# Moving work from VectorE to ScalarE and GpSimd, and the causal mask from TensorE to GpSimd, in a two-layer attention and expert kernel

## The chip, the core and the metric

The kernel runs on one NeuronCore of a Trainium2 chip. The metric is the time of one execution on the device in microseconds (us), the median over runs; lower is better. Engines are named as the profile names them: PE is TensorE (PEld its weight loads), DVE is VectorE, ACT is ScalarE, POOL is GpSimd, SP is the engine that issues most of the transfers.

## What is computed

Eight sequences of 512 tokens of width 128 go through one layer that has two parts, each behind a layer norm and each added to its input:

```python
x = x + attn(layernorm(x))        # 16 heads of width 8, full softmax, projection, residual inside
x = x + ffn(layernorm(x))
# attn: zn = layernorm(z)*scale + bias; q,k,v = zn @ w_qkv; softmax(q k^T / sqrt(8)) v @ w_proj + b + z
# ffn:  h = rms(x)*n1; q = rms_head(h wq^T), k = rms_head(h wk^T), v = h wv^T
#       causal softmax attention, @ wo^T, first 32 columns set to 0; x = x + that
#       xf = rms(x)*n2; softmax router over 4 experts, the best 2 renormalised
#       out = sum_e wts[:, e] * expert_e(xf), first 32 columns set to 0; x = x + out
```

The experts are small networks of width 256 with GELU or SiLU between their products (`e0` two products, `e1` gated, `e2` four in a row, `e3` three).

## The kernel before

A sequence is four blocks (`BLOCKS`) of 128 tokens; activations lie with tokens on the partitions. The program calls the full attention "layer 0" and the causal one "layer 1". Attention number n works in one of two sets of buffers, and the attentions follow each other as (0,0), (1,0), (0,1), (2,0), (1,1), ... (sequence, layer), so that layer 0 of a sequence lies beside layer 1 of the one before.

One attention goes like this. `norm_t` transposes the normalised tokens on PE, `qk` and `v` project them. q and k are written as sums of three bf16 parts each ("prepared"): `part1` (DVE lines 835 and 837) and `part2` (lines 842 to 850) make the parts, `parts_in_rows` on ACT (683 to 685) and POOL (608 to 610) copies them into `q_tok` and `k_tok`, and 12 transposing DMAs turn these into `q_t` and `k_t`. In layer 1 `head_rms` (802 to 824) normalises each head first. Then come 64 `score` tiles (PE line 1026 into one of three PSUM banks called `small`; DVE line 859 takes the row maximum of each). In layer 1 line 1029 adds the causal mask to a tile by one more product, identity times a matrix of -1e30 above the diagonal. The negated maximum goes into the rows of `q_tok` (`max_rows`, POOL 618 and 620, PE 1040, ACT 690), so that a second product, `shifted` (PE 1053, two banks called `wide`), gives scores that have the maximum already taken off, keys on the partitions; layer 1 again adds a mask by a product of 128 columns (1056). ACT line 699 takes the exponential into `probs`, a ring of four steps, and `values` (PE 1071) multiplies it by v and a column of ones, in one PSUM bank `pv`. ACT copies that out (709), PE transposes it (`group_out`), DVE divides (869, 871).

Beside the attentions stand five norms per sequence (`stats` and `apply` with w = 0 to 4; lines 767, 770, 786, 789 on DVE, the reciprocal root on POOL, 588), where w = 3 and 4 are the rms norms ahead of layer 1 and of the experts; the router (`route`); eight products of experts (`expert`, PE 1115, ACT 731, DVE 942 for the gate); and `down`, four times per sequence, the last products of all experts for 128 tokens (PE 1127), which DVE weights and adds to `x1` in four dependent instructions (950).

The order on every engine is fixed ahead of time. `Plan` lists tasks per engine with a cost each, what they wait for and which PSUM bank they take; `Plan.run` starts tasks one after the other by rank: the longest way to the end by these costs, plus a number of the task's name in `FIRST`, less `SWITCH` for an ACT function of another table. A `score` or `shifted` on PE gets `FEED` added if the engine it feeds would run dry within `AHEAD` us. Each engine then executes its list in order and waits on semaphores.

Of the kernel before, what the change touches and what calls it, by code (L numbers as in the profile page):

```python
# [6 lines left out]
ALU = mybir.AluOpType  # L7
# [6 lines left out]
P = 128  # L14
# [31 lines left out]
AHEAD = 0.2  # L46
FEED = {"dve": 100.0, "act": 0.0}
# [28 lines left out]
SHIFT = {"pe": ((0.45,) * 4, (0.55, 0.44, 0.33, 0.22)), "act": ((0.97,) * 4, (0.97, 0.76, 0.58, 0.38))}  # L76
# [3 lines left out]
class Plan:  # L80
# [14 lines left out]
    def tasks(self):  # L95
        do = self.do
        for s in range(SEQS):
# [9 lines left out]
            for w in range(5):  # L107
                source = (("sp", ("load", s)), ("dve", ("apply", s, 0)), ("dve", ("project", s, 0)), ("dve", ("apply", s, 2)),
                          ("dve", ("project", s, 1)))[w]
                do("dve", ("stats", s, w), 1.5, source, chain("apply", w))  # L110
                do("pool", ("stats", s, w), 2.2 if w >= 3 else 1.5, ("dve", ("stats", s, w)))
                taken = (past("pool", "res1", s), past("pe", "norm_t", s, 0), past("pool", "project", s, 1, back=2),
                         past("pe", "norm_t", s, 1), past("pe", "norm_t", s, 2))[w]
                do("dve", ("apply", s, w), 1.2, ("pool", ("stats", s, w)), taken,
                   past("dve", "apply", s, 4, back=2) if w == 2 else None)
            do("pool", ("res1", s), 2.6, ("dve", ("apply", s, 1)), chain("stats", 2))
            for w in range(3):
                task = ("norm_t", s, w)
                do("pe", task, 0.45, ("dve", ("apply", s, (1, 3, 4)[w])), take="small")
# [13 lines left out]
            do("dve", ("route", s, 1), 3.2, ("act", ("route", s, 0)), past("dve", "down", s, BLOCKS - 1))  # L133
            needs = {4: 2, 5: 3, 6: 4}
            for u, cost in enumerate((1.82, 1.82, 1.82, 0.91, 3.5, 1.82, 3.5, 1.82)):
# [4 lines left out]
                else:  # L140
                    do("act", task, 0.6 if u == 3 else 1.0, ("pe", task), past("pe", "down", s, BLOCKS - 1), give=task, table="gelu")
            for k in range(BLOCKS):
                task = ("down", s, k)
                do("pe", task, 1.85, ("dve", ("expert", s, 1)), *(("act", ("expert", s, u)) for u in (5, 6, 7)),
                   ("pe", ("down", s, k - 1)) if k else None, ("pool", ("project", s, 1)), ("dve", ("route", s, 1)), take="small")
                do("dve", task, 1.5, ("pe", task), ("pool", ("project", s, 1)), ("dve", ("route", s, 1)),
                   ("dve", ("down", s, k - 1)) if k else None, give=task)
            do("sp", ("store", s), 0.5, ("dve", ("down", s, BLOCKS - 1)))

    def preparation(self, s, layer, past):  # L150
# [11 lines left out]
        do("act", ("qk", s, layer), 1.0, ("pe", ("qk", s, layer)), prior("dve", "part1"), give=("qk", s, layer))  # L162
# [3 lines left out]
        if layer:  # L166
            for n, cost in enumerate((2.8, 3.4, 2.6)):
                do("dve", ("head_rms", s, n), cost, ready, prior("pool", "parts_in_rows"), prior("dve", "part2"))
                ready = ("dve", ("head_rms", s, n))
        do("dve", ("part1", s, layer), 2.0, ready, prior("act", "parts_in_rows"), prior("pool", "parts_in_rows"), prior("dve", "part2"))  # L170
        do("dve", ("part2", s, layer), 1.6, ("dve", ("part1", s, layer)), same_set("sp", "rows", 1),
           same_set("pe", "max_rows", GROUPS - 1))
        do("act", ("parts_in_rows", s, layer), 2.7, ("dve", ("part2", s, layer)))
        do("pool", ("parts_in_rows", s, layer), 4.7, ("dve", ("part2", s, layer)), prior("sp", "rows", 2))
# [4 lines left out]
    def attention(self, s, layer, past):  # L179
# [17 lines left out]
        for i in range(STEPS):  # L197
# [9 lines left out]
            task = ("values", s, layer, i)  # L207
            do("pe", task, VALUES[layer][kb], ("act", ("shifted", s, layer, i, 0)), ("act", ("shifted", s, layer, i, 1)),
# [14 lines left out]
    def run(self):  # L223
# [16 lines left out]

        banks = {"wide": [0.0] * 2, "small": [0.0] * SMALL}
# [9 lines left out]
        while done < len(self.parts):  # L251
            began = False
            for name in LAG:
# [3 lines left out]
                for key, time in ready[name].items():  # L257
# [3 lines left out]
                    rank = way[key] - (SWITCH if kind and kind != table else 0.0) + FIRST.get(key[1][0], 0.0)  # L261
# [37 lines left out]
SWITCH = 3.0  # L299
FIRST = {'score': 1, 'route': -202, 'parts_in_rows': 25, 'load': 0, 'expert': -201, 'norm_t': 84, 'res1': -40, 'shifted': -44, 'part2': 44, 'down': 45, 'values': -198, 'max_rows': 23, 'qk': 79, 'head_rms': -10, 'rows': -100, 'project': 75, 'v': 4, 'stats': 11, 'group_out': 2}  # L300
# [9 lines left out]
def program(nc, t, out):  # L310
    with ExitStack() as ctx:
# [9 lines left out]

        room = sb("room", [P, 5 * 2 * TOKENS])
# [10 lines left out]
        h_e3d = hid["h_e3"][:, 0, :]  # L333
        wt = sb("wt", [P, NWT, P])
# [4 lines left out]
        qk_w = sb("qk_w", [P, 2, HD])  # L339
# [4 lines left out]
        mask_kq = sb("mask_kq", [P, P], BF16)  # L344
# [72 lines left out]
        n_ready = [sem(f"n_ready{i}") for i in range(3)]  # L417
        res1_ready = sem("res1_ready")
        u_ready = sem("u_ready")
        sum_ready = sem("sum_ready")  # L420
        parts_ready = [sem(f"parts_ready{i}") for i in range(2)]
# [4 lines left out]
        kt_landed = [sem(f"kt_landed{i}") for i in range(2)]  # L426
        max_ready = [sem(f"max_ready{i}") for i in range(2)]
        logits_ready = sem("logits_ready")
# [3 lines left out]
        plan = Plan()  # L432

# [27 lines left out]

        def flat(a):
            return a.rearrange("p a n -> p (a n)")
# [7 lines left out]
        def _(sp):  # L471
# [26 lines left out]
            for name, s, *args in plan.order["sp"]:  # L498
# [24 lines left out]
                elif name == "store":  # L523

                    freed(sp, ("down", s, BLOCKS - 1))
# [4 lines left out]
        def _(pool):  # L530
# [10 lines left out]
            for i, value in enumerate((LN_EPS, RMS_EPS, -0.5)):  # L541
# [8 lines left out]
            nc.gpsimd.affine_select(out=mask_f[:, 1, :], in_=mask_f[:, 1, :], compare_op=ALU.is_ge, fill=MASKED,  # L550
                                    base=0, pattern=[[1, P]], channel_multiplier=-1)
# [603 lines left out]
```

## Time and profile before

| what | us |
|---|---|
| median of 3 runs (1178.34 to 1179.4) | 1178.36 |
| the profiled execution | 1176.64 |
| its span, first to last instruction | 1174.9 |
| PE busy | 1046.8 (89%), 7224 matmuls |
| PE weight loads busy | 532.6 (45%) |
| DVE busy | 880.1 (75%), 2167 instructions |
| ACT busy | 695.9 (59%), 860 |
| POOL busy | 214.1 (18%), 389 |
| share of PE in the chain that ended last | 67% (DVE 12%, issue 9%, ACT 7%, POOL 1%) |

Matmuls are pipelined: the row of one lasts until its result is written, while the next begins earlier. So a busy PE in the table is not one at its peak, and what a product costs PE is read from the distance between two starts.

### The profile page before, as it was taken

The numbers are of one execution on the slowest core, as the hardware profiler recorded it, in microseconds if no ns is written. First come the engines' busy times: TensorE is split into PE (matmuls) and PEld (weight loads), VectorE is DVE, ScalarE is ACT, GpSimd is POOL, SyncE is SP. The second block draws the span as 40 slices with busy tenths as digits, with TensorE's granted clock in tenths as the row PEclk, the third lists the DMA queues.
The fourth block names the chain that finished last, engine by engine and source line by source line (L and its number), as shares of the span: only waits on it lengthen the run. The fifth ranks groups of instructions, "written<-read, shape, count | busy, mean of one in ns | idle before, by whom it ended". The sixth has DMA issues, their size and how long they took to land.

```text
span 1174.9 us, 20203 instructions
## 1 busy us (share of the span) xinstructions
PE 1046.8 (89%) x7224; PEld 532.6 (45%) x7346; DVE 880.1 (75%) x2167; ACT 695.9 (59%) x860; POOL 214.1 (18%) x389
## 2 busy tenths in 40 slices
PE   2489869888999899989999899988999999989997
PEld 1323324433454455434554455433464435546554
DVE  2398987898789877897778877888768874687633
ACT  1247647447864766557665677545756783574644
POOL 7310221202321111220220211220110230110100
PEclk9579979989999999999999999999999999999999
DMA  3470027306070415006060233205042005050000
GB/s 87 88 136 1 10 43 116 68 1 108 2 118 1 84 34 98 21 1 108 11 118 1 46 64 67 61 1 108 1 73 47 1 11 107 1 100 19 2 1 18
DMA packets 215376, 58.15 MB, mean 49 GB/s; under 512 B 203881, under 2 KB 215278, under 8 KB 215278
## 3 DMA queue, kind: packets, MB, share of 16 engines
q1 hardware_dynamic: 215278, 56.85, 26.4%
q8 instruction: 60, 0.98, 0.3%
q14 instruction: 38, 0.31, 0.1%
HBM read 4.40 MB, written 2.10 MB: 6 GB/s over the span
## 4 chain that ended last, share of the span: by engine, by line
PE 67%; DVE 12%; issue 9%; ACT 7%; POOL 1%; DVEq 1%; SPq 1%; POOLq 0%; DMA 0%; another core or an unknown queue 0%; ACTq 0%
PE pv L1071 14%; PE small L1026 12%; PE wide L1053 12%; PE wide L1115 11%; DVE neg_max L859 6%; PE small L1127 4%; PE small L978 3%; ACT probs L699 3%; PE wide L1000 3%; PE small L1029 2%; PE small L1040 2%; PE wide L1056 2%; DVEq L753 1%; ACT q_t L690 1%; PE small L1010 1%
## 5 line engine op out<-in xcount | busy, mean ns | idle before, releaser
L859 DVE TENSOR_REDUCE neg_max<-small 128x1 f32<-128x512 f32 (+3 forms) x1024 | 545.5, 582 | 119.2 <-PE small L1029 64.7
L699 ACT ACTIVATE probs<-wide 128x1024 f32<-128x1024 f32 (+3 forms) x512 | 421.1, 865 | 167.7 <-PE wide L1053 70.9
L1026 PE MATMUL small<-k_t,q_t 128*128 128x512 bf16 (+3 forms) x932 | 291.1, 352 | 41.3 <-DVE neg_max L859 33.7
L1053 PE MATMUL wide<-q_t,k_t 128*128 128x512 bf16 (+3 forms) x994 | 263.6, 342 | 14.1 <-ACT probs L699 8.0
L1071 PE MATMUL pv<-probs,v_one 128*32 128x512 f32 (+3 forms) x2048 | 229.6, 525 | 3.9 <-ACT probs L699 2.6
L1026 PEld LDWEIGHTS small<-k_t,q_t 128*128 128x128 bf16 x1024 | 96.6, 99 | 250.7 <-DVE neg_max L859 97.7
L1053 PEld LDWEIGHTS wide<-q_t,k_t 128*128 128x128 bf16 x1024 | 93.0, 98 | 108.7 <-ACT probs L699 45.9
L618 POOL CAST q_tok<-neg_max 128x16 bf16<-128x16 f32 x64 | 17.6, 276 | 524.9 <-DVE neg_max L859 524.9
L1029 PE MATMUL small<-mask_qk,id_b 128*128 128x128 bf16 x512 | 106.1, 220 | 2.1 <-issue 0.2
L690 ACT ACTIVATE q_t<-small 128x1024 bf16<-128x1024 bf16 x64 | 65.4, 1023 | 66.3 <-PE small L1040 66.2
L1056 PE MATMUL wide<-mask_kq,id_b 128*128 128x128 bf16 x512 | 100.3, 220 | 0.4
L731 ACT ACTIVATE room<-wide 128x1024 f32<-128x1024 f32 x48 | 49.2, 1024 | 82.0 <-PE wide L1115 71.2
L1115 PE MATMUL wide<-room,wt 128*128 128x512 f32 x160 | 73.9, 600 | 5.8 <-ACT room L731 5.8
L1071 PEld LDWEIGHTS pv<-probs,v_one 128*32 128x32 f32 x2048 | 42.1, 108 | 72.8 <-issue 63.0
L1115 PE MATMUL wide<-n_t,wt 128*128 128x512 f32 x144 | 68.4, 602 | 0.6 <-ACT probs L699 0.4
L950 DVE SCALAR_TENSOR_TENSOR x<-small,wts,x 128x96 f32<-128x96 f32 x128 | 40.6, 317 | 29.7 <-PE small L1127 21.2
L1127 PE MATMUL small<-wt,room 128*128 128x96 f32 x512 | 61.2, 276 | 1.8 <-ACT room L731 1.8
L1127 PEld LDWEIGHTS small<-wt,room 128*128 128x128 f32 x512 | 58.8, 192 | 6.8 <-issue 3.4
L1029 PEld LDWEIGHTS small<-mask_qk,id_b 128*128 128x128 bf16 x512 | 50.4, 98 | 13.1 <-issue 4.8
L1056 PEld LDWEIGHTS wide<-mask_kq,id_b 128*128 128x128 bf16 x512 | 50.4, 98 | 7.1
L709 ACT ACTIVATE o_t<-pv 128x512 f32<-128x512 f32 x64 | 38.5, 601 | 19.3 <-PE pv L1071 15.7
L1115 PEld LDWEIGHTS wide<-room,wt 128*128 128x128 f32 x160 | 28.8, 190 | 42.2 <-issue 32.0
(136 smaller groups left out, 1034.0 us busy)
## 6 DMA issues: line engine op xcount, KB each, us to landing
x<-in_L_attn_z_dram SPq DMA_DIRECT2D x8, 256.0 KB, 2.9
k_t<-k_tok SPq DMA_TRANSPOSE x128, 3.4
out_dram<-x SPq DMA_DIRECT2D x8, 256.0 KB, 2.3
q_t<-q_tok SPq DMA_TRANSPOSE x64, 3.4
room<-in_L_ffn_e_l_dram SPq DMA_DIRECT2D x2, 256.0 KB
room<-in_L_ffn_e_up_dram SPq DMA_DIRECT2D x2, 128.0 KB
room<-in_L_ffn_e_w_dram SPq DMA_DIRECT2D x2, 128.0 KB
room<-in_L_ffn_e_l_dram SPq DMA_DIRECT2D x2, 128.0 KB
```

Of the source, the lines that this page charges most:

```text
L690: nc.scalar.activation(flat(q_t[SET[s, layer]][:, 2 * g:2 * g + 2, :]), bank[:, :].bitcast(BF16), ACT.Copy).then_inc(free, 1)
L699: nc.scalar.activation(probs[:, step % RING, 2 * half:2 * half + 2, c0:], bank[:, :, c0:], ACT.Exp).then_inc(free, 1)
L731: ins = nc.scalar.activation(hid[target], bank[:, :, :], fn)
L859: ins = nc.vector.tensor_reduce(neg_max[:, SET[s, layer], qb, h:h + 1], bank[:, 0:width], AX.X, ALU.max, negate=True)
L950: ins = nc.vector.scalar_tensor_tensor(out=x1[s % X1][:, k, KEPT:], in0=bank[:, OUTC * e:OUTC * (e + 1)], scalar=wts[:, k, e:e + 1], in1=x ...
L1026: ins = nc.tensor.matmul(bank[:, 0:width], q_t[SET[s, layer]][:, h // 2, P * qb:P * (qb + 1)], k_t[SET[s, layer]][:, h % 2, h // 2, 0:widt ...
L1029: ins = nc.tensor.matmul(bank[:, P * qb:width], id_b[:, :], mask_qk[:, :], start=False, stop=True)
L1053: ins = nc.tensor.matmul(bank[:, k, c0:], k_t[SET[s, layer]][:, k, pair, P * kb:P * (kb + 1)], q_t[SET[s, layer]][:, pair, c0:], start=Tru ...
L1056: ins = nc.tensor.matmul(bank[:, k, c0:c0 + P], id_b[:, :], mask_kq[:, :], start=False, stop=True)
L1071: ins = nc.tensor.matmul(pv[32 * j:32 * j + 32, c0:], v_one[SET[s, layer]][:, kb, GROUP * g + j, :], probs[:, step % RING, j, c0:], start= ...
L1115: ins = nc.tensor.matmul(bank[:, a, :], wt[:, at + len(srcs) * a + k, :], moving, start=(k == 0), stop=(k == len(srcs) - 1))
L1127: ins = nc.tensor.matmul(bank[:, OUTC * e:OUTC * (e + 1)], hid[source][:, a, P * k:P * (k + 1)], wt[:, at + a, KEPT:], start=(a == 0), sto ...
```

## The change

1. The rms norms w = 3 and 4 leave DVE: ACT takes the sum of squares (four `Square` with `accum_out`) and scales (four `Copy` with a scale per partition); POOL needs one addition and the power instead of three and the power.
2. In layer 1 the squares for `head_rms` are made by ACT straight from PSUM, and the two weights of q and k are multiplied once at the start and applied to the keys alone.
3. The first bf16 part is a copy on ACT (from PSUM in layer 0, from `qk` in layer 1), the second too; DVE keeps one subtraction. The third part of q and the clearing of its two maximum rows go to POOL.
4. `down` is done twice per sequence for 256 tokens, in a `wide` bank; DVE multiplies by the weights in one instruction into `scaled` (inside the expert buffer `h_l2`), and POOL adds the four experts and `x1` in three.
5. The mask of layer 1's `shifted` leaves PE: POOL writes zeros into the diagonal block of the exponentials (`affine_select` on two heads, 128 columns each), and `values` waits for POOL. The mask of the `score` tiles stays on PE.
6. `Plan` gets the new tasks and costs, `AHEAD` 1.2 for 0.2, `FEED["dve"]` 300 for 100, `SWITCH` 0 for 3, and new numbers in `FIRST`, some of them by layer or index.

```diff
-AHEAD = 0.2
-FEED = {"dve": 100.0, "act": 0.0}
+AHEAD = 1.2
+FEED = {"dve": 300.0, "act": 0.0}
...
+                if layer:
+                    do("pool", task, 0.45, ("act", task))
+            task, made = ("values", s, layer, i), "pool" if layer else "act"
...
+                if name == "down":
+                    k = args[0]
+                    if k == 0:
+                        pool.wait_ge(sum_ready, s + 1)
+                    freed(pool, ("down", s, k))
+                    out2 = x1[s % X1][:, 2 * k:2 * k + 2, KEPT:]
+                    add(scaled[:, :, 0:2, :], scaled[:, :, 0:2, :], scaled[:, :, 2:4, :])
+                    pool.drain()
+                    add(scaled[:, :, 0, :], scaled[:, :, 0, :], scaled[:, :, 1, :])
+                    pool.drain()
+                    add(out2, out2, scaled[:, :, 0, :]).then_inc(down_ready, 1)
...
+                    nc.gpsimd.memset(rows[:, :, :, MAX_ROW:MAX_ROW + 2], 0.0)
+                    nc.gpsimd.tensor_tensor(rows[:, :, :, 4 * HD:5 * HD],
...
+                elif name == "shifted":
+                    layer, i, half = args
+                    c0 = P * (i % BLOCKS)
+                    diagonal = probs[:, STEP_AT[s, layer, i] % RING, 2 * half:2 * half + 2, c0:c0 + P]
+                    freed(pool, ("shifted", s, layer, i, half))
+                    nc.gpsimd.affine_select(out=diagonal, in_=diagonal, compare_op=ALU.is_ge, fill=0.0, base=0,
+                                            pattern=[[0, 2], [1, P]], channel_multiplier=-1).then_inc(masked, 1)
...
+                        ins = nc.scalar.activation(n[w - 2][:, k, :], y[s % 2][:, k, :], ACT.Square, scale=float(D) ** -0.5,
+                                                   accum_out=ms2[w][:, k:k + 1])
...
+                        ins = nc.scalar.activation(n[w - 2][:, k, :], y[s % 2][:, k, :], ACT.Copy, scale=rstd[w][:, k:k + 1])
...
+                    if layer:
+                        nc.scalar.activation(rest[:, :, :, :], made, ACT.Square)
+                    else:
+                        nc.scalar.activation(part1[:, :, :, :], made, ACT.Copy).then_inc(f1_ready[0], 1)
+                    nc.scalar.activation(qk[:, :, :, :], made, ACT.Copy).then_inc(free, 1)
...
+                    nc.scalar.activation(part2[:, :, :, :], rest[:, :, :, :], ACT.Copy).then_inc(f2_ready[layer], 1)
...
-                    for e in range(EXPERTS):
-                        ins = nc.vector.scalar_tensor_tensor(
...
+                    nc.vector.tensor_tensor(scaled, bank[:, :, 0:EXPERTS * OUTC].rearrange("p k (e n) -> p k e n", e=EXPERTS),
+                                            wts[:, 2 * k:2 * k + 2, :].unsqueeze(3).broadcast_to([P, 2, EXPERTS, OUTC]), ALU.mult
...
-                                               q_t[SET[s, layer]][:, pair, c0:], start=True, stop=not layer)
-                        if layer:
-                            ins = nc.tensor.matmul(bank[:, k, c0:c0 + P], id_b[:, :], mask_kq[:, :], start=False, stop=True)
+                                               q_t[SET[s, layer]][:, pair, c0:], start=True, stop=True)
...
+                        if layer:
+                            pe.wait_ge(masked, MASKED_BY["shifted", s, layer, i, half])
```

The order itself changes in most places. On ACT, in the middle of a sequence, the changed program has the squares (L715) and the scaling (L723) of the rms norm ahead of layer 1 among the exponentials (L786) of another attention:

```order
L804 ACTIVATE att_t<-small 128x512
L786 ACTIVATE probs<-wide 128x1024
L715 ACTIVATE n,msq<-y 128x128 x4
L777 ACTIVATE q_t<-small 128x1024
L786 ACTIVATE probs<-wide 128x1024 x3
L723 ACTIVATE n<-y,rstd 128x128 x4
L786 ACTIVATE probs<-wide 128x1024 x3
L703 ACTIVATE n_t<-small,cols 128x512
```

Before, only the last of these three steps of the norm, the copy `n_t`, was in this list; the squares and the scaling are now between exponentials that the `values` products wait for.

At the end of the program PE had, before, the last `values` (L1071) between the expert products (L1115) of sequence 6, and the steps of sequence 7 that lead to its own experts between more of them (L978 transposes, L1092 the projection):

```order
L1115 MATMUL wide<-n_t,wt 128x512 x2
L1071 MATMUL pv<-probs,v_one 32x384 x4
L1071 MATMUL pv<-probs,v_one 32x256 x4
L1071 MATMUL pv<-probs,v_one 32x128 x4
L1115 MATMUL wide<-n_t,wt 128x512
L1115 MATMUL wide<-room,wt 128x512 x4
L978 MATMUL small<-id_f,o_t 128x128 x4
L1115 MATMUL wide<-n_t,wt 128x512 x2
L978 MATMUL small<-id_f,att 128x128 x4
L1115 MATMUL wide<-room,wt 128x512 x4
L1092 MATMUL small<-wt,att_t 128x96 x4
```

In the changed program (L1135 `values`, L1041 transposes, L1156 projection, L1164 router, L1179 experts, L1193 `down`) the experts of sequence 6 stand further up, and the same place reads:

```order
L1135 MATMUL pv<-probs,v_one 32x256 x4
L1135 MATMUL pv<-probs,v_one 32x128 x4
L1041 MATMUL small<-id_f,o_t 128x128 x4
L1041 MATMUL small<-id_f,att 128x128 x4
L1156 MATMUL small<-wt,att_t 128x96 x4
L1041 MATMUL small<-id_f,n 128x128 x4
L1164 MATMUL small<-gate_t,n_t 128x4 x4
L1179 MATMUL wide<-n_t,wt 128x512 x9
L1179 MATMUL wide<-room,wt 128x512 x10
L1193 MATMUL wide<-wt,room 128x96 x32
```

Nothing of another sequence stands between the last `values` and the last experts any more.

On POOL the changed program has the masks (L669) in one list with the rows of a preparation (L642 to L644, and L650 and L651, which came from DVE) and with `max_rows` (L660, L662):

```order
L643 COPY k_tok<-part 128x32x3x8
L644 COPY k_tok<-part 128x32x2x8
L650 MEMSET q_tok 128x64x2
L651 TENSOR_TENSOR q_tok<-rest,part 128x64x8
L660 CAST q_tok<-neg_max 128x4x4
L662 TENSOR_TENSOR q_tok<-neg_max,q_tok 128x4x4
L669 AFFINE_SELECT probs<-probs 128x2x128
L660 CAST q_tok<-neg_max 128x4x4
L662 TENSOR_TENSOR q_tok<-neg_max,q_tok 128x4x4
L669 AFFINE_SELECT probs<-probs 128x2x128 x7
```

Before, this list had no mask, no L650 and no L651 in it: the seven masks in a row are a step that PE's `values` now wait for.

## Rows read from the trace of the kernel before

**Rows 1.** Windows: each stage with its length, busy time of each engine, PE clock, DMA.
```profile
0.00:59.70 59.70, 19.10 (x74) 15.80 (x76) 16.71 (x61) 11.06 (x14) 32.34 (x45) 0.74 0.40 89
59.70:359.30 299.60, 264.69 (x1793) 115.03 (x1825) 255.00 (x566) 183.35 (x224) 56.89 (x109) 0.93 0.33 58
359.30:1118.50 759.20, 713.18 (x5131) 371.31 (x5219) 589.12 (x1472) 478.78 (x601) 121.98 (x231) 0.99 0.25 46
1118.50:1174.90 56.40, 49.83 (x231) 30.43 (x228) 19.29 (x71) 22.69 (x24) 2.88 (x5) 0.98 0.04 10
```

**Rows 2.** Chain that ended last: start, length on the chain, what; PE's products.
```profile
82.59 0.43 PE wide L1053 x2
83.24 1.00 PE pv L1071 x8
...
359.27 1.91 PE wide L1115 x4
...
432.29 1.81 PE small L1127 x16
...
998.47 3.49 PE wide L1115 x8
```

**Rows 3.** Timeline of PE: start, busy, line, tile, shape; mask products among the shifted scores.
```profile
531.21 0.22 PE L1053 MATMUL wide<-q_t,k_t 128*128 128x128 bf16 x1
531.26 0.22 PE L1056 MATMUL wide<-mask_kq,id_b 128*128 128x128 bf16 x1
531.32 0.22 PE L1053 MATMUL wide<-q_t,k_t 128*128 128x128 bf16 x1
```

**Rows 4.** Timeline of DVE: five row maxima on end.
```profile
518.94 3.07 DVE L859 TENSOR_REDUCE neg_max<-small 128x1 f32<-128x512 f32 x5
```

**Rows 5.** Lines by form, DVE: count, busy us, mean ns, idle before; work that leaves.
```profile
L950 DVE SCALAR_TENSOR_TENSOR x<-small,wts,x 128x96 f32<-128x96 f32 x128 | 40.6, 317 | 29.7 <-PE small L1127 21.2 <-issue 1.1
L850 DVE TENSOR_TENSOR q_tok<-rest,part 128x512 bf16<-128x512 f32 x16 | 16.6, 1037 | 3.6 <-issue 3.6
L789 DVE TENSOR_SCALAR n<-y,rstd 128x128 f32<-128x128 f32 x64 | 15.8, 309 | 1.3 <-POOL rstd L588 1.1
L767 DVE BATCH_NORM_STATS2 bn<-y 128x6 f32<-128x128 f32 x64 | 14.0, 281 | 1.3
L842 DVE CAST part<-rest 128x1024 bf16<-128x1024 f32 x16 | 11.1, 694 | 1.5
L942 DVE TENSOR_TENSOR room<-room,wide 128x1024 f32<-128x1024 f32 x8 | 9.7, 1211 | 20.8 <-PE wide L1115 19.7 <-ACT room L731 1.1
L886 DVE TENSOR_TENSOR y<-small,y 128x384 f32<-128x384 f32 x8 | 4.5, 558 | 9.1 <-PE small L1092 8.9
```

**Rows 6.** The same view, ACT and POOL: the nearest forms to the work that arrives.
```profile
L662 ACT ACTIVATE qk<-wide 128x1024 f32<-128x1024 f32 x16 | 16.4, 1024 | 30.5 <-PE wide L1000 30.5
L709 ACT ACTIVATE o_t<-pv 128x512 f32<-128x512 f32 x64 | 38.5, 601 | 19.3 <-PE pv L1071 15.7 <-PE small L978 3.1
L588 POOL TENSOR_TENSOR rstd<-ms,eps 128x4 f32<-128x4 f32 x40 | 41.0, 1025 | 5.7
L608 POOL TENSOR_TENSOR k_tok<-rest,part 128x256 bf16<-128x256 f32 x32 | 21.2, 664 | 95.8 <-DVE part L842 82.7 <-DMA k_t<-k_tok 13.1
L548 POOL TENSOR_SCALAR_AFFINE_SELECT room<-room 128x128 f32<-128x128 f32 x1 | 0.3, 293 | 0.0
```

**Rows 7.** Timeline of PE: the last `values` products, ending at 1118.5.
```profile
1117.01 1.50 PE L1071 MATMUL pv<-probs,v_one 128*32 128x384 f32 x24
```

**Rows 8.** Timeline, POOL and DVE: two additions on POOL beside a scaling on DVE.
```profile
134.89 1.27 POOL L572 TENSOR_TENSOR res<-x,z 128x512 f32<-128x512 f32 x1
135.18 2.79 DVE L786 TENSOR_SCALAR y<-x,mv,rstd 128x128 f32<-128x128 f32 x4
136.30 1.33 POOL L572 TENSOR_TENSOR res<-res,b_proj 128x512 f32<-128x512 f32 x1
...
508.12 1.10 DVE L786 TENSOR_SCALAR z<-x,mv,rstd 128x128 f32<-128x128 f32 x4
```

More of the change, by code:

```diff
@@ L140, in tasks @@
                 else:
-                    do("act", task, 0.6 if u == 3 else 1.0, ("pe", task), past("pe", "down", s, BLOCKS - 1), give=task, table="gelu")
-            for k in range(BLOCKS):
+                    do("act", task, 0.6 if u == 3 else 1.0, ("pe", task), past("pe", "down", s, 1), past("pool", "down", s, 1) if u == 4 else None, give=task, table="gelu")
+            for k in range(2):
                 task = ("down", s, k)
[L144 to L148, printed above, removed]
+                do("pe", task, 3.7, ("dve", ("expert", s, 1)), *(("act", ("expert", s, u)) for u in (5, 6, 7)),
+                   ("pe", ("down", s, k - 1)) if k else None, ("dve", ("route", s, 1)), ("act", ("expert", s, 6)), take="wide")
+                do("dve", task, 1.0, ("pe", task), ("dve", ("route", s, 1)), ("pool", ("down", s, k - 1)) if k else None, give=task)
+                do("pool", task, 2.4, ("dve", task), ("pool", ("project", s, 1)))
+            do("sp", ("store", s), 0.5, ("pool", ("down", s, 1)))
     def preparation(self, s, layer, past):
@@ L239, in run @@
         assert len(way) == len(self.parts)
+        rank_of = {key: way[key] + FIRST.get(key[1][0], 0.0) + FIRST.get(key[1][:1] + key[1][2:3], 0.0) for key in self.parts}
         banks = {"wide": [0.0] * 2, "small": [0.0] * SMALL}
@@ L260, in run @@
                         continue
-                    rank = way[key] - (SWITCH if kind and kind != table else 0.0) + FIRST.get(key[1][0], 0.0)
+                    rank = rank_of[key] - (SWITCH if kind and kind != table else 0.0)
                     if key[1][0] in ("score", "shifted") and name == "pe":
@@ L432, in program @@
         plan = Plan()
+        MASKED_BY = {task: n + 1 for n, task in enumerate(task for task in plan.order["pool"] if task[0] == "shifted")}
         def fill(task):
@@ L1062, in _ @@
                     c0 = P * kb if layer else 0
-                    freed(pe, ("shifted", s, layer, i, 0))
-                    freed(pe, ("shifted", s, layer, i, 1))
+                    for half in range(2):
+                        if layer:
+                            pe.wait_ge(masked, MASKED_BY["shifted", s, layer, i, half])
+                        else:
+                            freed(pe, ("shifted", s, layer, i, half))
                     if i == 0:
```

210 lines of the change are left out of this document (118 added, 92 removed).

## The prediction
> **What bounds the kernel now.** I read the windows first, then the chain that ended last, then the timelines. The windows [rows 1] cut the span at the first score product (59.7), at the first expert product (359.3, the start of its row in [rows 2]) and at the end of the last `values` (1117.01 + 1.50, [rows 7]). The reader is to see that no engine is full in a stage that matters except PE: busy 88% and 94% of the second and third stage, with DVE at 85% and 78%, ACT at 61% and 63%, POOL under 20%.
>
> Since busy PE rows overlap, I count what its products cost by the distance of their starts. In the chain [rows 2] two shifted products of 512 columns take 0.43, so 0.215 each; eight rows of `values` (one step of four heads) 1.00; eight rows of an expert 3.49; sixteen of `down` 1.81. In the timeline [rows 3] a product of 128 columns and a mask product each take 0.055. One sequence has 128 score tiles (26.2), 128 shifted products (26.0 with their masks), 32 steps of `values` (27.2, the shorter causal ones taken as 0.8, 0.6 and 0.4), 38 expert rows (16.6), 64 `down` rows (7.2), and transposes, projections and router (about 18, the same before and after): **121 us**, 968 for eight. Counted over the order, the three stages after 59.7 hold 234.6, 677.7 and 49.0 of it. They took 299.6, 759.2 and 56.4 [rows 1]. So **65.0, 81.5 and 7.4 us are lost**, 154 in all; 35, 46 and 7 of that is idle PE in the same windows, the rest short waits and products at the lower clock: the granted clock is 0.93 in the second stage, where PE idles most, and 0.99 in the third, so part of that stage ran at the lower of the two levels (1.2 against 2.4 GHz).
>
> Where is it lost? I cut the order of DVE at every sixteenth score and summed both engines' work in each piece, DVE at 0.60 for a maximum over 512 (3.07 for five, [rows 4]). Before the first expert 9 of 21 pieces hold more work for DVE than for PE, by 36.9 us in sum; after it 12 of 42, by 27.0. In these pieces PE has to wait for DVE, whatever the order inside: 64 of the 154. The rest is what queues in a fixed order lose.
>
> **What the change does to PE.** It removes 512 mask products of `shifted`, 0.055 each: 28 us. Nothing is added; `down` has the same rows. 961.3 becomes 933.1: stages of 224.1, 682.1 and 26.9, the last one short because only one sequence's experts stand behind the last `values`.
>
> Against this speaks the Trainium skill, "Perfetto Trace Analysis", Identifying the Most-Contended Engine: busy matmuls are a bad measure of how near TensorE is to its limit, weight loads busy are a better one. By that the 45% of weight loads in the table above would leave PE much room, and the mask term would be nothing. The distances bear this out only in part: 961 of 1174.9 is 82%, and in the third stage 677.7 of 759.2 is 89%. A PE with room is among the rivals.
>
> **What it does to DVE.** Out go the four instructions of each old `down` (40.6), the third part of q (16.6), the rms scaling (15.8), its statistics (14.0), the two casts (one 11.1, the other of the same shape: 22.2), the squares (8, at 1.211 of a product of that shape: 9.7): 118.9 [rows 5]. In come 16 products of 768 elements, between 0.558 (384) and 1.211 (1024), so about 0.95 each, 15.2. Net at least 104 of 880 busy (the aggregates and half of a scaling, some 11 more, are not counted). Over the new order 8 of the first 21 pieces still hold more for DVE, by 25.7; **of the later 42 none does**, and PE exceeds DVE there by some 20%.
>
> **What ACT and POOL get.** ACT: 128 small instructions of 128 elements. By the forms of 512 and 1024 (0.601 and 1.024, [rows 6]) one takes 0.28; I use up to 0.4 for the scale per partition: 36 to 51. And 16 second reads of q and k and 24 copies of 1024 elements, 40 x 1.02 = 41. So 77 to 92 on 696, some 70% of the new span. POOL: 256 masks of 2 x 128. The nearest row is the same operation on half the size, 0.293; the upper end is 0.664, two inputs of 256 elements; I take 0.4, so 102 (75 to 170). The third part of q is twice the 0.664 form, 1.33 x 16 = 21; the three additions per `down`, by size about 2.2 x 16 = 35. With 7 us of small ones gone, POOL stands at about 365, a third of the span. I cost all this at nothing on the path, because it lies beside PE. What covers a mask is PE's own work between a shifted product and its `values`: at the median some 7 us in the new order, in a tenth of the steps under 2. If that cover is gone, a mask costs its 0.4 and two handovers. On POOL up to 6 us of preparation rows stand ahead of masks (two of 0.664, four copies, then the 1.33), and the masks behind them wait; their `values` come later in PE's order too.
>
> **The two ends.** The start gets about 0.8 (a copy on ACT at 1.02 for a cast on DVE at 0.69, twice, and little else): 60.5 to the first score. At the end the path from the last `values` to the first expert is bare: copy 0.6, transposes, division, transposes, copy 0.6, projection, addition, four squares 1.1, addition and power 1.3 (0.2 to 0.3 and 1.025), scaling 1.1, transposes, copy 0.7, router: about 11 us, of which PE works 2. Before, experts of sequence 6 filled it. Then the first expert products run at the lower clock after this idling (the start shows 0.74 in a stage that PE mostly idles), some 3 us, and the last `down` ends on POOL, some 1.5 later than on DVE. With the 7.4 of before for table loads and PSUM banks: 21 lost.
>
> **The sum.** Ramp: 65.0 less the 11.2 that the pieces lose, 54. Middle: between 54.5 (81.5 less 27.0) and 20 (if short waits shrink as well, since DVE now has a fifth of slack); I take 38, nearer the first. 60.5 + 933.1 + 54 + 38 + 21 = 1106.6. The profiled run took 1176.64 for a span of 1174.9, and the median is 1.7 above that run: +3.5, **1110 us**, 5.8% less than 1178.36.
>
> **Rivals.**
> *ScalarE's queue becomes late (1142).* The new squares and scalings stand among exponentials and wait for DVE, then POOL; all exponentials behind them wait too. For it: 16 scalings wait for POOL's power (1.025 and an addition), which may itself stand behind masks. If each of the 16 loses 2 us, 32 us come back: 1142. About the same comes out if PE has room in the causal stages, so that waits covered the 28 us of masks: 1138. Against: three exponentials (0.92 each) stand between squares and scaling in the order. 0.18.
> *GpSimd blocks VectorE (1209, slower).* [rows 8] show it: a scaling of four instructions takes 2.79 beside two additions on POOL, and 1.10 without, as if each had waited for POOL to finish. The Trainium skill, "SBUF — State Buffer", Who interferes with whom, says the same of an exclusive lock on a shared pair of ports; by that rule the trace agrees. As a mechanism of this kernel: what stays on DVE of such forms (three scalings, the head norms, subtractions, route) is about 13.6 us per sequence, 109 in all. If all of it stretched by 2.79/1.10, DVE would have 163 more: 939 busy, 59 above now, less the 28 of masks: 31 slower, 1209. It decides from 132 us of blocking (104 + 28) on. Against: POOL is idle two thirds of the time and its masks are short, 0.4 against 1.27. 0.05.
> *The order packs better (1080).* The middle loses only 20 and the ramp 12 less. For it: no piece after the first expert holds more for DVE. 0.10.
> *The change does nothing (about 1178).* The bare end and new waits eat the 28 and the 38. 0.02.
>
> **How the numbers follow.** The forecast, 1090 to 1130, has 0.65. Faster by over 0.2% (about what a measurement can tell from no change, 2.4 us) holds for it, the first and the third rival: 0.93, of which I give 0.02 to worse unknowns: 0.91. Same 0.02, slower 0.07. The range 1075 to 1152 leaves out the slower cases, no change, and the far parts of both rivals that count as faster, together some 0.2.
>
> **What would show it.** Right: 512 fewer mask products; PE busy 92% or more between the first experts and the last `values`, in about 720 us; DVE busy near 770, ACT near 780, POOL near 365; waits of `values` for POOL under 10 us in sum; some 9 us of idle PE behind the last `values`. Wrong: long waits of ACT's exponentials behind the scalings, row maxima or scalings on DVE that are stretched, or a ramp as long as before.

## The result, and the profile after

The changed kernel takes **1115.01 us** (median of 4 runs, 1114.54 to 1116.15); beside it the kernel before took 1178.35. The ratio is **0.9464, with a 95% interval of 0.9448 to 0.9481**: faster by 5.4%. The forecast was 1110, the range 1075 to 1152. Two of the runs further below had one execution that took far longer than their others, the repeated maxima 1507 us (the one of which its profile was taken, so that profile is not read) and the repeated exponentials 3453; the ratios leave both out.

The windows of the changed kernel's profile (span 1112.9), cut at the same four events as [rows 1]; the columns are those of [rows 1], stretch, length, then busy PE, PEld, DVE, ACT, POOL, granted clock, DMA share, GB/s.

```profile
0.00:62.20 62.20, 19.83 (x74) 16.93 (x76) 13.65 (x56) 13.49 (x16) 32.67 (x45) 0.73 0.41 90
62.20:344.10 281.90, 252.21 (x1658) 107.69 (x1686) 229.48 (x507) 199.14 (x278) 80.68 (x163) 0.95 0.34 61
344.10:1063.30 719.20, 699.03 (x4863) 364.70 (x4943) 524.59 (x1201) 531.26 (x768) 233.75 (x475) 1.00 0.27 49
1063.30:1112.90 49.60, 33.31 (x130) 20.22 (x130) 7.82 (x28) 15.13 (x26) 6.79 (x9) 0.80 0.02 6
```

Against the forecast's stage work (224.1, 682.1, 26.9) the lost time is 57.8, 37.1 and 22.7. Before, it was 65.0, 81.5 and 7.4: the ramp gave back 7 us, the middle stage 44, and the bare tail took 15. The middle's granted clock is 1.00, the tail's 0.80.

The lines by form of the same profile: work that arrived, with count, busy us, mean ns, idle before.

```profile
L669 POOL TENSOR_SCALAR_AFFINE_SELECT probs<-probs 128x256 f32<-128x256 f32 x256 | 103.1, 417 | 125.1 <-ACT probs L786 122.7
L1016 DVE TENSOR_TENSOR room<-wide,wts 128x768 f32<-128x768 f32 x16 | 15.3, 958 | 51.8 <-PE wide L1193 41.0 <-POOL x L598 10.7
L723 ACT ACTIVATE n<-y,rstd 128x128 f32<-128x128 f32 x64 | 20.3, 392 | 3.7 <-POOL rstd L622 3.7
L715 ACT ACTIVATE n<-y 128x128 f32<-128x128 f32 x64 | 18.9, 298 | 18.5 <-DVE y L953 9.5 <-DVE y L875 9.0
L715 ACT ACTIVATION_READ_ACCUMULATOR n<-y 128x1 f32 x64 | 12.0, 188 | 0.0
L875 DVE TENSOR_SCALAR y<-x,mv,rstd 128x128 f32<-128x128 f32 x32 | 10.4, 387 | 0.1
```

The mask and the `down` product are as estimated (0.4 and 0.95). The squares bring an instruction that the diff doesn't show, the accumulator's read, 64 times 0.188. The scaling `y` fell from 702 to 387 ns without having been touched: by the starts and ends of the rows, 23 of its 32 instructions stood beside an addition on POOL ([rows 8]) before, and 2 do now.

The waits of the same profile: who waited for whom, us in sum, times, longest.

```profile
PE pv L1135 <- POOL probs L669: 1.3, 4, 0.6
PE wide L1116 <- ACT probs L786: 10.4, 33, 1.6
PE small L1089 <- DVE neg_max L926: 10.1, 30, 1.6
DVE neg_max L926 <- PE small L1092: 93.2, 162, 12.3
```

`values` hardly waits for the masks. DVE waits for PE's score tiles: 93.2 us on this line, where the kernel before had 64.7.

### The profile page after: what moved, and what is told of

Its sections match the earlier page's. It is cut to its first block, busy times and chain, and to the rows that moved or that the text cites. A ratio compares the mean times of both kernels' runs of the same rounds, so it can differ in the third digit from the quotient of the medians.

```text
span 1112.9 us, 19195 instructions
## 1 busy us (share of the span) xinstructions
PE 1004.4 (90%) x6722; PEld 509.5 (46%) x6834; DVE 775.5 (70%) x1791; ACT 759.0 (68%) x1086; POOL 353.9 (32%) x691
## 4 chain that ended last, share of the span: by engine, by line
PE 73%; ACT 7%; issue 6%; DVE 5%; SPq 4%; POOL 2%; DMA 1%; POOLq 1%; DVEq 0%; ACTq 0%
PE pv L1135 15%; PE wide L1116 13%; PE small L1089 13%; PE wide L1179 12%; PE wide L1193 5%; ACT probs L786 4%; PE small L1041 4%; PE wide L1063 3%; PE small L1103 2%; DVE neg_max L926 2%; PE small L1092 2%; SPq L550 2%; SPq L545 2%; PE small L1156 1%; PE small L1073 1%
## 5 line engine op out<-in xcount | busy, mean ns | idle before, releaser
L926 DVE TENSOR_REDUCE neg_max<-small 128x1 f32<-128x512 f32 (+3 forms) x1024 | 554.3, 586 | 140.7 <-PE small L1092 93.2
L786 ACT ACTIVATE probs<-wide 128x1024 f32<-128x1024 f32 (+3 forms) x512 | 418.3, 864 | 95.1 <-PE wide L1116 50.6
L1089 PE MATMUL small<-k_t,q_t 128*128 128x512 bf16 (+3 forms) x950 | 297.3, 344 | 12.6 <-DVE neg_max L926 10.1
L1116 PE MATMUL wide<-q_t,k_t 128*128 128x512 bf16 (+3 forms) x986 | 253.3, 341 | 21.4 <-ACT probs L786 10.4
L1135 PE MATMUL pv<-probs,v_one 128*32 128x512 f32 (+3 forms) x2048 | 227.8, 524 | 1.9 <-POOL probs L669 1.3
L660 POOL CAST q_tok<-neg_max 128x16 bf16<-128x16 f32 x64 | 16.4, 256 | 407.8 <-DVE neg_max L926 407.8
L669 POOL TENSOR_SCALAR_AFFINE_SELECT probs<-probs 128x256 f32<-128x256 f32 x256 | 103.1, 417 | 125.1 <-ACT probs L786 122.7
L1116 PEld LDWEIGHTS wide<-q_t,k_t 128*128 128x128 bf16 x1024 | 79.1, 98 | 112.5 <-ACT probs L786 50.7
L1092 PE MATMUL small<-mask_qk,id_b 128*128 128x128 bf16 x512 | 108.8, 221 | 3.0 <-issue 1.0
L1135 PEld LDWEIGHTS pv<-probs,v_one 128*32 128x32 f32 x2048 | 42.5, 108 | 74.2 <-issue 56.6
L1179 PE MATMUL wide<-n_t,wt 128*128 128x512 f32 x144 | 71.2, 624 | 1.2 <-ACT room L820 0.8
L1179 PE MATMUL wide<-room,wt 128*128 128x512 f32 x160 | 70.8, 594 | 1.3 <-ACT room L820 1.3
L1193 PEld LDWEIGHTS wide<-wt,room 128*128 128x128 f32 x512 | 58.4, 192 | 7.6 <-DVE room L1016 3.4
L1193 PE MATMUL wide<-wt,room 128*128 128x96 f32 x512 | 59.5, 276 | 1.9 <-ACT room L820 1.3
L1092 PEld LDWEIGHTS small<-mask_qk,id_b 128*128 128x128 bf16 x512 | 50.6, 99 | 21.1 <-issue 4.9
L1016 DVE TENSOR_TENSOR room<-wide,wts 128x768 f32<-128x768 f32 x16 | 15.3, 958 | 51.8 <-PE wide L1193 41.0
L1179 PEld LDWEIGHTS wide<-room,wt 128*128 128x128 f32 x160 | 29.6, 190 | 38.0 <-issue 29.8
L598 POOL TENSOR_TENSOR room<-room 128x384 f32<-128x384 f32 (+1 forms) x32 | 25.4, 793 | 62.4 <-DVE room L1016 60.2
```

What stands on the lines that cost most here:

```text
L669: nc.gpsimd.affine_select(out=diagonal, in_=diagonal, compare_op=ALU.is_ge, fill=0.0, base=0, pattern=[[0, 2], [1, P]], channel_multiplier ...
L786: nc.scalar.activation(probs[:, step % RING, 2 * half:2 * half + 2, c0:], bank[:, :, c0:], ACT.Exp).then_inc(free, 1)
L926: ins = nc.vector.tensor_reduce(neg_max[:, SET[s, layer], qb, h:h + 1], bank[:, 0:width], AX.X, ALU.max, negate=True)
L1089: ins = nc.tensor.matmul(bank[:, 0:width], q_t[SET[s, layer]][:, h // 2, P * qb:P * (qb + 1)], k_t[SET[s, layer]][:, h % 2, h // 2, 0:widt ...
L1092: ins = nc.tensor.matmul(bank[:, P * qb:width], id_b[:, :], mask_qk[:, :], start=False, stop=True)
L1116: ins = nc.tensor.matmul(bank[:, k, c0:], k_t[SET[s, layer]][:, k, pair, P * kb:P * (kb + 1)], q_t[SET[s, layer]][:, pair, c0:], start=Tru ...
```

## The experiments

All medians are of 4 runs (of 5 for the repeated maxima), the verdicts ratios to the kernel before, which ran beside them (1177.6 to 1178.4). Differences are to the changed kernel's 1115.0.

**The order alone.** The kernel before with the changed kernel's ranking numbers (and the line that adds them up); its work untouched.

```
-AHEAD = 0.2
-FEED = {"dve": 100.0, "act": 0.0}
+AHEAD = 1.2
+FEED = {"dve": 300.0, "act": 0.0}
...
-SWITCH = 3.0
+SWITCH = 0.0
```

> The work of the kernel before, laid out with the ranking numbers of the changed one. The theory (DVE's load and PE's masks set the time) expects little of the order alone: DVE still has 880 us to do and PE 961, so 1160 to 1185. The rival (the order's numbers gave most of the gain, the moved work little) expects 1140 or less.

1229.58 us, ratio 1.0433 (1.0418 to 1.0449): slower than before by 52. Neither expectation holds. Waits of PE's scores and transposes for row maxima, in this run and then in the kernel before:

```profile
PE small L1039 <- DVE neg_max L872: 32.0, 50, 9.4
PE small L991 <- DVE neg_max L872: 23.1, 6, 8.1
```

```profile
PE small L1026 <- DVE neg_max L859: 33.7, 63, 9.4
PE small L978 <- DVE neg_max L859: 5.4, 4, 3.3
```

They are 55 us instead of 39, the transposes' share alone 18 more. That is 16 of the 52. The granted clock of the whole run is 0.935 instead of 0.964; what that and the other waits cost is not taken apart. The new ranking numbers are no better in themselves: with the old work they are worse.

**The mask back on PE**, in the changed order, without GpSimd's zeros:

```
                         ins = nc.tensor.matmul(bank[:, k, c0:], ...
-                                               q_t[...], start=True, stop=True)
+                                               q_t[...], start=True, stop=not layer)
+                        if layer:
+                            ins = nc.tensor.matmul(bank[:, k, c0:c0 + P], id_b[:, :], mask_kq[:, :], start=False, stop=True)
```

> The changed kernel in the same order, with the 512 mask products of the shifted scores back on PE and no mask on GpSimd. The theory (PE's own work sets the time between the first score and the last values) expects nearly all of 512 x 0.055 = 28 us back: 20 to 28 more than the changed kernel, 1135 to 1143. The rival (PE has room, the gain is DVE's) expects 8 more at most, 1123 or less; with the handover over GpSimd gone it may even be faster.

1132.25, ratio 0.9614 (0.9600 to 0.9629): 17.2 more, between the two. Its second and third stage in the windows:

```profile
60.30:346.30 286.00, 261.77 (x1801) 114.82 (x1799) 228.56 (x507) 200.97 (x279) 59.09 (x109) 0.95 0.34 61
346.30:1080.70 734.40, 725.16 (x5345) 389.42 (x5343) 524.50 (x1201) 534.75 (x769) 154.14 (x272) 1.00 0.27 48
```

The middle holds 400 masks (5345 rows; 4945 in the same order without them, further below), 22 us at 0.055; it is 15.2 longer (734.4 less 719.2). Where the rest went shows in one stretch of the order, six shifted tiles from 384 columns down to 128 and the next tile, on PE's timeline. First with the masks on PE, then the changed kernel:

```profile
508.92 0.33 PE L1121 MATMUL wide<-q_t,k_t 128*128 128x384 bf16 x1
509.08 0.22 PE L1124 MATMUL wide<-mask_kq,id_b 128*128 128x128 bf16 x1
509.14 0.33 PE L1121 MATMUL wide<-q_t,k_t 128*128 128x384 bf16 x1
509.30 0.22 PE L1124 MATMUL wide<-mask_kq,id_b 128*128 128x128 bf16 x1
509.36 0.38 PE L1094 MATMUL small<-k_t,q_t 128*128 128x512 bf16 x1
...
513.17 0.59 PE L1121 MATMUL wide<-q_t,k_t 128*128 128x512 bf16 x2
```

```profile
503.74 0.49 PE L1116 MATMUL wide<-q_t,k_t 128*128 128x384 bf16 x2
504.07 0.38 PE L1089 MATMUL small<-k_t,q_t 128*128 128x512 bf16 x1
...
507.80 0.38 PE L1116 MATMUL wide<-q_t,k_t 128*128 128x512 bf16 x1 [0.29 <-ACT probs L786]
```

The first tile takes 0.44 with its two masks (508.92 to 509.36) and 0.33 without (503.74 to 504.07): the price of 0.055 is right. The whole stretch takes 4.25 and 4.06: of twelve masks' 0.66 only 0.19 are saved, since PE, sooner done, waits at the end for a wide bank that an exponential has yet to empty. This is one stretch; that the rest of the difference goes the same way is not shown.

**Both masks**, the products on PE and the zeros on GpSimd:

> The changed kernel with both masks: the 512 mask products on PE again, and GpSimd's zeros as well. Against the run with the mask on PE alone it shows what the 256 instructions on GpSimd and their handover cost. The theory expects 0 to 6 us more than that run, since PE has other work between a shifted product and its values; the rival (GpSimd's masks lie on the path, or hold up DVE) expects 15 or more.

1133.42, ratio 0.9619 (0.9603 to 0.9635): 1.2 more than with the products alone, about what the intervals can tell. GpSimd's 103 us and their handover cost next to nothing, as forecast.

**Masks twice on GpSimd:**

```
+                    nc.gpsimd.affine_select(out=diagonal, ...)
+                    pool.drain()
                     nc.gpsimd.affine_select(out=diagonal, ...).then_inc(masked, 1)
```

> Each of the 256 masks on GpSimd is issued twice, with a drain between, so that GpSimd has some 107 us more (256 x 0.417). The theory (POOL's work lies beside PE's) expects 0 to 10 us more than the changed kernel, 1115 to 1125. The rival (GpSimd blocks VectorE, or the masks lie on the path of the values) expects over 40 more, 1155 or more, and two-input forms on DVE that take longer than in the changed kernel.

1141.73, ratio 0.9689 (0.9675 to 0.9704): 26.7 more, again between the two. PE's wait for the masks in this run, where the changed kernel has 1.3:

```profile
PE pv L1138 <- POOL probs L672: 16.3, 23, 1.2
```

So the cover of a mask holds for 0.4 and gives way at twice that: 15.0 of the 26.7 are in this wait, the rest is not taken apart. The other half of the rival is real, but small. One step of the head norm, with no masks on GpSimd (the run with the mask back on PE), with them (the changed kernel), and with them twice:

```profile
L902 DVE TENSOR_TENSOR hstep<-hstep,hrstd 128x128 f32<-128x128 f32 x24 | 7.0, 292 | 1.8
L897 DVE TENSOR_TENSOR hstep<-hstep,hrstd 128x128 f32<-128x128 f32 x24 | 7.3, 306 | 1.8
L900 DVE TENSOR_TENSOR hstep<-hstep,hrstd 128x128 f32<-128x128 f32 x24 | 7.6, 317 | 1.8
```

By starts and ends of the rows, 5 of these 24 stand beside a mask in the run with masks twice and take 0.411 in the mean, the other 19 take 0.293. The scaling `y` does the same, 342 without masks and 387 with them. The Trainium skill, "SBUF — State Buffer", Who interferes with whom, has a two-input VectorE instruction contend with a GpSimd instruction that reads SBUF. The rows of the head norm agree. But few instructions meet a mask (of the 16 subtractions over 1024 one does, 1.238 in the mean against 1.237), so DVE's busy time hardly moves: 774.5 without masks, 775.5 with them, 778.0 with them twice.

**More work on DVE, in two places.** First the row maximum of every third score tile of the first layer issued twice, 176 instructions:

> Every third row maximum of the first layer (176 of 512) is issued twice, so that DVE has 176 x 0.60 = 106 us more, about what the change took off it. The theory (DVE's excess in pieces of the order was 27 + 11 of the loss, and short waits grow with its load) expects 25 to 45 us more than the changed kernel, 1140 to 1160. The rival (DVE is off the path, PE alone sets the time) expects 8 more at most.

1190.39, ratio 1.0105 (1.0088 to 1.0122): 75 more for some 106 us of work (176 at 0.60), beyond either expectation. Then other instructions, off the maxima, each issued three times:

```
+                    for again in range(2):
+                        nc.vector.tensor_tensor(scaled, ...)
+                        settle()
                     nc.vector.tensor_tensor(scaled, ...).then_inc(free, 1)
...
+                    for again in range(2):
+                        nc.vector.tensor_tensor(rest[...], ..., ALU.subtract)
+                        settle()
                     nc.vector.tensor_tensor(rest[...], ..., ALU.subtract).then_inc(rest_ready[layer], 1)
...
+                        nc.vector.tensor_reduce(hsum[:, :], ...)
+                        settle()
+                        nc.vector.tensor_reduce(hsum[:, :], ...)
+                        settle()
                         nc.vector.tensor_reduce(hsum[:, :], ...)
```

> The repeated maxima cost 75 us for 106 us or a little more of DVE. Here DVE gets 90 us outside the maxima, where the change took it away: the product of down, the subtraction in the first part and the sums of squares are issued three times each (2 x (15.3 + 19.8 + 9.7)). If DVE's load counts wherever it stands (each us some 0.7), 63: about 1178, and the change's relief of DVE is what gave its gain. If only the maxima count, whose three small banks PE waits for, 20 at most: 1135 or less.

1212.91, ratio 1.0296 (1.0279 to 1.0313): 98 more for 90 us of work (DVE 865.2 busy against 775.5). The third stage in its windows, and PE's waits:

```profile
360.30:1158.00 797.70, 738.97 (x4945) 379.96 (x4943) 591.13 (x1261) 531.86 (x768) 241.31 (x475) 0.96 0.25 44
```

```profile
PE small L1101 <- DVE neg_max L934: 26.9, 42, 3.7
PE small L1115 <- POOL q_tok L662: 14.7, 11, 2.1
PE wide L1128 <- DVE room L1028: 9.9, 6, 4.3
```

The middle is 78.5 longer, with DVE busy only 74% of it. PE waits for maxima (26.9, in the changed kernel 10.1), for the rows that GpSimd makes of late maxima (14.7, there 2.6), and for `down`. The granted clock falls to 0.96, so some products also ran at the lower level. DVE's load counts in both places: a us added costs about 0.7 at the maxima and 1.09 here. What a us taken off DVE was worth, no run isolates.

**More work on ACT, in two places.** First the exponentials of every fourth step of the first layer twice:

```
+                    if layer == 0 and i % 4 == 0:
+                        nc.scalar.activation(probs[...], bank[:, :, c0:], ACT.Exp)
+                        act.drain()
                     nc.scalar.activation(probs[...], bank[:, :, c0:], ACT.Exp).then_inc(free, 1)
```

> The exponentials of every fourth step of the first layer (64 instructions) are issued twice, so that ACT has 64 x 0.97 = 62 us more. The theory (ACT lies beside PE) expects 0 to 12 us more than the changed kernel, 1115 to 1127, what there is of it before the first expert, where ACT is busiest. The rival (ScalarE's queue is late) expects 30 or more, 1145 or above.

1169.39, ratio 0.9918 (0.9902 to 0.9935): 54 more for 63 us of work (ACT 822.0 busy, 759.0 in the changed kernel). The theory's 12 was far off. Where it goes stands in PE's waits:

```profile
PE wide L1119 <- ACT probs L789: 43.6, 64, 1.5
```

There are two wide banks, and a shifted product waits until the exponential has emptied one: 43.6 us instead of 10.4, 33 of the 54. Is it the place? The same amount in the preparation, where nothing on PE waits at once: the three copies of q's rows and the second cast, issued twice.

> The repeated exponentials cost 54 us for 63 us of ACT. Here ACT gets 61 us as well, but in the preparation: the three copies that fill the rows of q and the cast of the second part are issued twice (16 x (2.74 + 1.06)). If it is the place that counts (an exponential holds one of two wide banks for which PE's next shifted products wait), this costs 15 at most: 1130 or less. If every us on ACT costs some 0.86 wherever it stands, 52: about 1167.

1153.13, ratio 0.9789 (0.9775 to 0.9804): 38 more for 57 us (ACT 815.6 busy). Between the two: the place counts (0.67 a us instead of 0.86), but neither of these is free. Copies in ACT's queue hold up the exponentials behind them; the wait for a wide bank is 21.6 here.

**The order's three scalars as before**, on the changed kernel (`AHEAD`, `FEED` and `SWITCH` undone, the ranking numbers kept):

> The changed kernel with the three scalar numbers of its order as before (0.2 us for looking ahead, 100 for a starving DVE, 3 for a table switch), the ranking numbers as changed. With the old work the new numbers cost 51 us. The theory (with DVE relieved the order has slack and matters little) expects within 8 of the changed kernel; the rival (each order fits one set of loads, any other costs tens) expects 20 or more.

1193.41, ratio 1.0129 (1.0114 to 1.0144): 78 more, and the whole gain gone, with the same work on every engine but one. ACT loads its tables more often; its lines by form, of this run and of the changed kernel:

```profile
L820 ACT ACT_TABLE_LOAD x26 | 33.4, 1283 | 25.5 <-PE wide L1179 25.3
L786 ACT ACT_TABLE_LOAD x20 | 25.7, 1283 | 12.2 <-PE wide L1116 11.9
```

```profile
L820 ACT ACT_TABLE_LOAD x16 | 20.5, 1283 | 18.6 <-PE wide L1179 18.6
L786 ACT ACT_TABLE_LOAD x7 | 9.0, 1283 | 7.4 <-PE wide L1116 7.3
```

23 loads more on these two lines, 1.283 each, are 29.5 us of ACT; at 0.67 to 0.86 a us that would be 20 to 25 of the 78. PE's waits for maxima and for exponentials are 22.5 and 17.3 instead of 10.1 and 10.4. The rest is not taken apart. What the new work would take under the old ranking numbers wasn't tried.

**The tail filled.** One more rule of the order, that the third expert product of sequence 6 waits for the last `values`:

```
-                do("pe", task, cost, ..., take="wide")
+                do("pe", task, cost, ...,
+                   ("pe", ("values", SEQS - 1, 1, STEPS - 1)) if s == SEQS - 2 and u in (2,) else None, take="wide")
```

> The changed kernel with one more rule for its order: the third expert product of sequence 6 waits for the last values, so that it, the two that need it and both down products of sequence 6 (16 us of PE work) stand between the handovers behind the last values. The theory (that path is bare, PE idles 9 us on it and then runs at the lower clock) expects 6 to 14 us less than the changed kernel, 1101 to 1109. The rival (the path is as long as its handovers, and what is put between them delays it) expects a change within 4 us either way.

1109.60, ratio 0.9417 (0.9403 to 0.9431): 5.4 less, a little under the lower end. The changed kernel's timeline from its last `values` to its first expert product, PE alone with the idle time before each:

```profile
1062.79 0.42 PE L1135 MATMUL pv<-probs,v_one 128*32 128x128 f32 x8 [0.24 <-POOL probs L669]
1063.98 0.66 PE L1041 MATMUL small<-id_f,o_t 128*128 128x128 f32 x4 [0.77 <-ACT o_t L796]
1065.35 0.65 PE L1041 MATMUL small<-id_f,att 128*128 128x128 f32 x4 [0.72 <-DVE att L938]
1066.75 2.03 PE L1156 MATMUL small<-wt,att_t 128*128 128x96 f32 x8 [0.75 <-ACT att_t L804]
1073.59 1.11 PE L1041 MATMUL small<-id_f,n 128*128 128x128 f32 x4 [4.81 <-ACT n L723]
1075.56 1.87 PE L1164 MATMUL small<-gate_t,n_t 128*128 128x4 f32 x8 [0.86 <-ACT n_t L703]
1077.29 1.20 PE L1179 MATMUL wide<-n_t,wt 128*128 128x512 f32 x1
```

The path takes 14.1 us (1063.2 to 1077.3), of which PE idles 7.9. The same transposes and router products with experts of sequence 6 between them, and that run's last window:

```profile
1064.39 0.66 PE L1042 MATMUL small<-id_f,n 128*128 128x128 f32 x4 [0.81 <-ACT n L724]
1065.45 3.78 PE L1194 MATMUL wide<-wt,room 128*128 128x96 f32 x32 [0.40 <-ACT room L821]
1069.07 0.98 PE L1165 MATMUL small<-gate_t,n_t 128*128 128x4 f32 x8
```

```profile
1050.80:1107.90 57.10, 44.42 (x214) 27.84 (x213) 12.26 (x30) 19.13 (x30) 11.22 (x15) 0.97 0.04 10
```

The idle 4.81 is 0.81, the router takes 0.98 instead of 1.87, the stage's clock is 0.97 instead of 0.80. The middle is 13.4 shorter, the tail 7.5 longer, for 16 us of work moved.

**The mask under the row maxima left out.** The maxima of the second layer are taken over the whole diagonal block, masked columns too:

```
                     ins = nc.tensor.matmul(bank[:, 0:width], ...
-                                           k_t[...], start=True, stop=not layer)
-                    if layer:
-                        ins = nc.tensor.matmul(bank[:, P * qb:width], id_b[:, :], mask_qk[:, :], start=False, stop=True)
+                                           k_t[...], start=True, stop=True)
```

> The changed kernel without the mask products of the score tiles of the second layer: the row maxima are then taken over the whole diagonal block, masked columns too, which is still a bound for the shift. PE loses 512 products of 128 columns, 28 us by the distance of their starts. The theory expects 20 to 28 less than the changed kernel, 1087 to 1095; the rival (PE has room, or DVE is next) expects 8 less at most, 1107 or more.

1098.08, ratio 0.9323 (0.9308 to 0.9337): 16.9 less, for 512 products. That is 0.033 each, as in the run with the mask back: with either family of masks some 0.6 of what PE is relieved of shows in the time.

**Both of these together:**

> The mask under the row maxima left out (17 less) and the experts of sequence 6 behind the last values (5 less) together. If they are independent, 1092 to 1094; if what PE gains in the middle goes to waits for DVE and ACT instead, 1096 to 1099. Maxima are taken over the whole diagonal block of the second layer, masked columns too.

1093.34, ratio **0.9281 (0.9267 to 0.9295)**: 21.7 less than the changed kernel, the sum of 16.9 and 5.4 but for 0.6. This version beats both kernels.

## Why the prediction held, and where its steps did not

The time came out 5 us above the forecast, inside its range, and the stages fit: start 62.2 (60.5), ramp 281.9 (278.1), middle 719.2 (720.1), tail 49.6 (47.9). In other runs with the same instructions up to there the start takes 60.6 to 62.1, so that term says little. The signs it named are there: 97% busy PE in a middle of 719 us (a weak sign at 92% or more, since it was 94% before, [rows 1]), 7.9 us of idle PE behind the last `values` (9), waits of `values` for POOL 1.3, DVE 775.5 (near 770), POOL 353.9 (365). ACT is at 759.0 where 780 was said, 63 more than before, though the rows of its new work add up to 98: instructions overlap their followers (four squares with their reads take 1.27 from first to last, not the 1.94 of their rows), and there are 26 table loads where there were 32, 7.7 us less.

**The mask on PE**, "0.055 each: 28 us". The mechanism is right, the size is not: 17.2. What the step left out is that PE, with less to do, comes to a full bank sooner. The rival in which PE has room (8 at most) is wrong by as much. The Trainium skill, "Perfetto Trace Analysis", Identifying the Most-Contended Engine, judges TensorE's headroom by weight loads busy and by the share of peak FLOPs, not by busy matmuls. Weight loads are busy for 46% of the span after the change; read as the prediction read it, that would make the term nothing, and the runs give 0.6 of the full price.

**The relief of DVE**, 38 of 81.5 lost in the middle. The net fits (37.1), its parts do not. The forecast took off what the pieces no longer hold of DVE's excess over PE, 27.0 in the middle and 11.2 in the ramp. Giving 90 us back in the new order costs 98, while the same count of pieces gives 49.2 for it (41.0 and 8.2) against the 25.7 that were there, 23.5 more. So DVE's slack by pieces of sixteen scores is not slack inside them. The waits show that much (26.9 for maxima instead of 10.1); that it is the three small banks, which let PE run only three tiles ahead, is argued from the program. And the order, which the forecast priced only through the pieces, costs 52 by itself with the old work. The chain through runs is 1177.6, new order 1229.6, work moved 1132.3, mask moved 1115.0: +52, -97, -17. The -97 holds the moved work and how well the order suits it; these runs don't part the two. Two errors of the forecast, each of tens of us and of opposite sign, went into one term, and that it came out right is luck.

**ACT and POOL "at nothing on the path".** For the masks on POOL it holds (1.2). For the other work that POOL got (the third part of q, the additions of `down`) no run shows it. For ACT it was not shown either: a us put on ACT in addition cost 0.67 in one place and 0.86 in another. What the 63 us that the change did add cost there stays open, since its order was laid out with them.

**The tail**, 21 lost: 22.7. PE idles 7.9 us on a bare path of 14.1, where 9 on a path of 11 were counted. Filling the path took back 5.4, so it is part of the cause; the rest of the 22.7 is not taken apart.

**The rivals.** ScalarE's queue late (1142): the scalings wait 3.7 us for POOL in all and the squares 18.5 for DVE, but PE waits only 10.4 for the exponentials (8.0 before), so no; the runs with more ACT work show how near that case is. GpSimd blocking VectorE (1209): the mechanism is there, beside POOL's additions and beside its masks, but it meets few instructions, and the scalings `y` as a whole grew shorter. (The rival's sum is off by a little: 109 us stretched by 2.79/1.10 are 167 more, not 163. Nothing hangs on it.)

## What to carry to other kernels

In this kernel, where four engines follow a fixed order through two or three PSUM banks, an engine that is 70% busy was not free: each us added to it cost 0.7 to 1.1, and each us of masks taken off the fullest engine gave back some 0.6. GpSimd, a third busy, took 103 us of masks for 1.2, and the next 102 for 26.7. Expect prices of this kind elsewhere, not zero, and measure them. Price the order apart from the work: lay the old work out in the new order before crediting the moved work with the gain. And look at what stands behind the last long loop; work that can wait fills it.

## What the runs showed that was not expected

A PE that is busy nearly without a gap, with others at 70%, does not make these others free. In the middle stage the 4945 products are busy for 713.6 us when masks are repeated on GpSimd and 715.1 when exponentials are, but the stage takes 741.0 and 750.6 (in the changed kernel's own profile 82 of these rows are missing, so its 699 of 719.2 is a lower bound; the 46 us of idle PE that the forecast read in [rows 1] are an upper bound for the same reason, since 5131 products stand there beside 5219 weight loads): what another engine makes PE wait comes on top, as if no slack on PE were left to take it up. A square with its sum is two instructions on ACT, 0.298 and 0.188, which overlap. And the granted clock of the middle is 1.00 where PE hardly idles and 0.96 where a loaded DVE makes it idle, so some products there ran at the lower level as well. Idling alone is not enough: with the repeated exponentials PE idles 35 us in that stage, and the clock is 1.00.
